# The sum over candidates in two attention layers: five products stored side by side, and one VectorE instruction in place of three

**Profiler page.** How to read it: one execution, slowest core, us unless ns; L and a number is a source line. 1 busy time by engine, 2 the same in 40 slices (tenths; PEclk the granted TensorE clock), 3 DMA queues, 4 the chain that set the end, 5 groups by cost and what they waited for, 6 DMA issues and landing times.

```text
span 8151.9 us, 234950 instructions
## 1 busy us (share of the span) xinstructions
PE 6374.6 (78%) x80590; PEld 5465.5 (67%) x80590; DVE 6089.9 (75%) x21048; ACT 3468.9 (43%) x7642; POOL 5196.1 (64%) x5432
## 2 busy tenths in 40 slices
PE   3666766666775885888878999799989999677776
PEld 2566655656664663555547888698878898566665
DVE  9666664555555997888867888688867888599996
ACT  0222222222222332666644555455545555455554
POOL 1777776777774222777756777577757777476664
PEclk9555555565556886898879999899989999788887
DMA  1100002000001221222211111111111111122221
GB/s 56 59 2 2 2 8 30 16 16 16 16 16 48 48 48 51 38 39 38 38 29 29 29 29 29 25 29 29 29 24 31 29 29 29 39 36 36 35 36 33
DMA packets 492317, 244.72 MB, mean 30 GB/s; under 512 B 267390, under 2 KB 476404, under 8 KB 489267
## 3 DMA queue, kind: packets, MB, share of 16 engines
q1 hardware_dynamic: 319064, 151.94, 8.4%
q0 software_dynamic: 173184, 91.94, 8.1%
HBM read 172.69 MB, written 70.71 MB: 30 GB/s over the span
## 4 chain that ended last, share of the span: by engine, by line
PE 28%; DVE 21%; issue 19%; POOL 17%; DMA 7%; ACT 4%; SPq 2%; DVEq 2%; POOLq 0%; ACTq 0%
PE bank L1670 15%; POOL d_sorted L624 8%; POOL d_slots L624 7%; DVE comb L1280 4%; PE bank L1569 4%; PE bank L1535 3%; DMA d_sorted<-row_st,pos_st 3%; DVE comb L1304 2%; ACT wide L1809 2%; DVE window L1321 2%; PE bank L1648 2%; DMA comb<-d_lo_a 2%; DVE conv L1117 2%; POOL comb L659 1%; SPq L449 1%
## 5 line engine op out<-in xcount | busy, mean ns | idle before, releaser
L649 POOL DMA_INDIRECT rows<-d_tab,idx_st x3321 | 3172.2, 955 | 1478.3 <-issue 882.8
L1882 ACT ACTIVATE conv<-bank 128x512 f32<-128x512 f32 x1476 | 1396.0, 1102 | 728.8 <-PE bank L1648 723.5
L1670 PE MATMUL bank<-comb 128*128 128x160 bf16 x16740 | 1231.0, 234 | 101.9 <-DVE comb L1304 68.9
L1670 PEld LDWEIGHTS bank<-comb 128*128 128x128 bf16 x16740 | 1157.6, 98 | 151.5 <-DVE comb L1304 99.8
L624 POOL DMA_INDIRECT d_sorted<-row_st,pos_st x984 | 944.0, 959 | 339.8 <-issue 305.7
L1569 PE MATMUL bank<-comb,wide 128*128 128x320 bf16 (+1 forms) x7440 | 922.9, 288 | 79.4 <-ACT wide L1814 76.7
L624 POOL DMA_INDIRECT d_slots<-pay_st,pos_st x784 | 757.8, 967 | 251.5 <-issue 251.5
L1569 PEld LDWEIGHTS bank<-comb,wide 128*128 128x128 bf16 x7440 | 681.6, 106 | 305.3 <-issue 77.7
L1462 PE MATMUL bank<-conv 128*128 128x25 f32 x3536 | 854.6, 368 | 0.0
L1462 PEld LDWEIGHTS bank<-conv 128*128 128x128 f32 x3536 | 818.1, 301 | 0.0
L1280 DVE TENSOR_SCALAR comb<-comb,colid 128x384 bf16<-128x384 f16 x1860 | 509.4, 337 | 372.1 <-PE bank L1670 365.6
(11 more groups left out here) (328 smaller groups left out, 12091.2 us busy)
## 6 DMA issues: line engine op xcount, KB each, us to landing
rows<-d_tab,idx_st POOLq DMA_INDIRECT x3321
comb<-d_lo SPq DMA_DIRECT2D x372, 96.0 KB
d_sorted<-comb SPq DMA_DIRECT2D x16, 1107.0 KB
rows<-d_sorted SPq DMA_DIRECT2D x123, 144.0 KB, 2.2
d_blk<-conv SPq DMA_DIRECT2D x246, 66.0 KB
comb<-d_lo_a SPq DMA_DIRECT2D x248, 64.0 KB
d_sorted<-row_st,pos_st POOLq DMA_INDIRECT x984, 2.1
d_slots<-pay_st,pos_st POOLq DMA_INDIRECT x784, 2.1
```

The costliest lines, as they stand in the source:

```text
L649: pool.indirect_dma_start(out=rows[b][:, r * f:(r + 1) * f], out_offset=None, in_=D[f"tab{l}"], in_offset=bass.IndirectOffsetOnAxis(ap=idx ...
L1670: last = mm(spread_x[:, j, :, :], oh[:, k, j * P:(j + 1) * P], xparts[:, part, :, :].rearrange("p (a k) f -> p k a f", k=LO)[:, k, :, :], ...
L1882: last = cp(view[:, i, :, :, :], bank[4 + i][:, :].rearrange("p (j b k) -> p j b k", j=R, k=16), ACT.Copy)
```

**Timings so far.**

| what | value |
|---|---|
| time, median of 3 executions | 8148.0 us (8144.11 to 8153.57) |
| profiled execution: time, span | 8153.81 us, 8151.9 us |
| busy PE / PEld | 6374.6 us (78%) / 5465.5 us (67%) |
| busy DVE | 6089.9 us (75%) |
| busy POOL | 5196.1 us (64%) |
| busy ACT | 3468.9 us (43%) |
| mean granted clock of TensorE | 0.787 of full speed |
| chain that ended last | PE 28%, DVE 21%, issue 19%, POOL 17%, DMA 7% |
| groups of the second layer | 3260 to 4218 us of the span |
| groups of the last layer | 7058 to 8076 us of the span |
| 3400 to 4100 us (second layer) | DVE busy 583.92 us, PE busy 598.45 us; 89 groups |
| 7200 to 8000 us (last layer) | DVE busy 747.05 us, PE busy 628.89 us; 96 groups |

**Reference program.**

```python
def _L1_gnn_ref(x, Wq, Wk, Wv, Wo, edge_index):        # second layer, 4 heads of 8
    src, dst = (edge_index[0], edge_index[1])
    q = (x @ Wq).reshape(N, 4, 8); k = (x @ Wk).reshape(N, 4, 8); v = (x @ Wv).reshape(N, 4, 8)
    scores = einsum('ehd,ehd->eh', q[dst], k[src]) * inv_sqrt_d
    m = segment_max(scores, dst, num_segments=N)
    e = exp(scores - m[dst])
    denom = segment_sum(e, dst, num_segments=N)
    msg = segment_sum(e[:, :, None] * v[src], dst, num_segments=N)
    return x + (msg / maximum(denom, 1e-16)[:, :, None]).reshape(N, 32) @ Wo

def _L3_gnn_ref(x, edge_index, Wq, Wk, Wv, Wout):      # last layer, 4 heads of 32
    sender, receiver = (edge_index[0], edge_index[1])
    s = einsum('hef,hef->eh', Q[:, receiver], K[:, sender]) * scale
    m = segment_max(s, receiver, num_segments=n)
    e = exp(s - m[receiver])
    denom = segment_sum(e, receiver, num_segments=n)
    num = segment_sum(e[..., None] * V[sender], receiver, num_segments=n)
    attn = where(denom > 0, num / denom, 0.0)
    return x + attn.mean(axis=1) @ Wout
```

**Modification.** The products of the five candidates (`a`) and the features (`c`) lie in SBUF as slot, feature, candidate, and no longer as slot, candidate, feature. The product still reads the candidates in PSUM with the feature innermost, so it now writes with a step of five floats (20 bytes). Where three additions followed (two pairs at once, then one pair, then the fifth), one reduction over the innermost axis writes the sums into the slots' rows. The semaphore between the additions goes away.

```diff
-        chosen_a = {l: wide[:, 1920:1920 + n * HI * GF[l]].rearrange("p (j a c) -> p j a c", j=n, c=GF[l]) for l, n in ATTC.items()}
+        chosen_a = {l: wide[:, 1920:1920 + n * HI * GF[l]].rearrange("p (j c a) -> p j c a", j=n, c=GF[l]) for l, n in ATTC.items()}
...
-        s_tree = sem("s_tree"); s_abs = sem("s_abs")
+        s_abs = sem("s_abs")
...
                     if l == 1:
                         for j in range(x):
-                            last = v.tensor_tensor(ch[:, j, :, :], spread_a[l][j],
+                            last = v.tensor_tensor(ch[:, j, :, :].rearrange("p c a -> p a c"), spread_a[l][j],
                                                    hi_sel_a[:, bass.ds(g, 1), XA - x + j, :].rearrange("p g a -> p (g a)").unsqueeze(2).to_broadcast([P, HI, f]), ALU.mult)
                     else:
-                        last = v.tensor_tensor(ch, bank[7][:, 0:x * HI * f].rearrange("p (j a c) -> p j a c", j=x, c=f),
+                        last = v.tensor_tensor(ch.rearrange("p j c a -> p j a c"), bank[7][:, 0:x * HI * f].rearrange("p (j a c) -> p j a c", j=x, c=f),
                                                hi_sel_a[:, bass.ds(g, 1), XA - x:, :].rearrange("p g j a -> p (g j) a").unsqueeze(3).to_broadcast([P, x, HI, f]), ALU.mult)
                     last.then_inc(s_chosen, 1)
                     mine = rows[b][:, (R - x) * f:R * f].rearrange("p (j c) -> p j c", c=f)
                     dve.wait_ge(s_chosen, n)
-                    v.tensor_tensor(ch[:, :, 0:2, :], ch[:, :, 0:2, :], ch[:, :, 2:4, :], ALU.add).then_inc(s_tree, 1)
-                    dve.wait_ge(s_tree, 2 * ((a - 1) * G + g) + 1)
-                    v.tensor_tensor(ch[:, :, 0, :], ch[:, :, 0, :], ch[:, :, 1, :], ALU.add).then_inc(s_tree, 1)
-                    dve.wait_ge(s_tree, 2 * ((a - 1) * G + g) + 2)
-                    v.tensor_tensor(mine, ch[:, :, 0, :], ch[:, :, 4, :], ALU.add).then_inc(s_sel, 1)
+                    v.tensor_reduce(mine, ch, AX.X, ALU.add).then_inc(s_sel, 1)
                     dve.wait_ge(s_sel, n)
```

**Estimate beforehand.** VectorE was taken to set the last layer's pace and share the second's with TensorE. Gains of 18 us (second) and 45 less some 5 (last), about 57 of 8148 us, gave 8092 us, range 8065 to 8155.

**Outcome.** The edit hardly moved the run time (+0.16%).

| | before | after |
|---|---|---|
| time, median of 20 | 8149.33 us (8138.47 to 8161.54) | 8162.91 us (8149.95 to 8178.58) |
| ratio after / before | | 1.0016, 95% interval 1.0010 to 1.0023 |
| busy DVE (profiled execution) | 6089.9 us | 6105.9 us |
| DVE instructions | 21048 | 20556 |
| mean granted clock of TensorE | 0.787 | 0.786 |

The kernel became slower by 13 us (8 to 19), where 57 us faster was forecast. The profiled execution of after, 8149.95 us with a span of 8147.9 us, is the fastest of its twenty, so its span, 4 us under that of before, is not the difference: the medians are. The durations of single instructions can be read from it.

The account below looks back on a forecast made before the run.

Parts of the forecast that it names:

- What bounds the two layers: VectorE sets the last layer's pace, busy 747 of 800 us; in the second it shares this with TensorE.
- the sum of all terms: Both layers: 18 us gained in the second, 45 in the last less some 5, together about 57 of 8148 us.
- some 5 us: Last layer: of the 45 us gained there, some 5 may come back as waits for TensorE.
- The cost of three additions and of one reduction: Per group, second and last layer: additions of 1.01 and 0.79 us go, a reduction of 0.82 and 0.49 us comes.
- The product stays near 0.48 us: Product of candidates and mask, both layers: writing with a step of 20 bytes was expected to leave it near 0.48 us.
- The rival: Product in both layers: strided write costs 0.27 us more each; second loses 34 us, last gains 12, 8170 us; slower 0.14.

**Why the prediction was wrong.**

The main cause: the product of candidates and mask, 320 elements from PSUM, takes 726 ns when it writes with a step of 20 bytes and 479 ns when it writes contiguously. The change bought a cheaper sum with a dearer product. With only the order altered in which the product goes over its operands, so that the step falls on its read of PSUM, the kernel took 8091 us where the change as made took 8154 us on the same chip, and before 8135 us. So the strided write costs 63 us by the medians, of the 91 us by which 369 products of 0.247 us more lengthen VectorE's work, and without it the change is a gain of 45 us (33 to 57).

**What bounds the two layers: right in the main, with too much for the last layer.** The forecast took VectorE to set the pace in the last layer, and to share it with TensorE in the second. With product and sum both contiguous (the sums then add other numbers, the work is the same) the kernel was 53 us faster (40 to 66), where the sum of all terms had given 57. The profiles place it, in single executions. From the first to the last product the second layer took 933 to 937 us with a contiguous write, and 946 to 958 with the code of before: 9 to 25 us less, where 18 were forecast. The last took 984 to 988 us, and 1014 to 1017 before: 26 to 34 us less, where 40 were (45 less 5). In 800 us of the last layer VectorE's waits for TensorE grew from 7.7 to 17.8 us with the step on the read, where the forecast had set some 5 us aside.

**The cost of three additions and of one reduction: right.** Per group 1.01 us (second layer) and 0.79 us (last) of additions and two gaps of 0.035 us went. From reductions of 256 and 1024 elements the forecast worked out 0.82 and 0.49 us for 640 and 320; the profile after shows 0.820 and 0.486.

**The product stays near 0.48 us: wrong, and this is the step that failed.** It was argued from a write with a step of 48 bytes that took 1.05 ns per element, about what a contiguous product takes. That instruction was a `tensor_scalar` with one source in SBUF. By itself, at 320 elements, this form takes 328 ns contiguous and 446 ns with that step: it had paid for its step, from a lower start. It had to be compared with its own contiguous form, which stood in the same view of the same stage before:

```profile
L930 DVE TENSOR_SCALAR conv<-wide 128x984 f32<-128x984 f32 x6 | 4.0, 673 | 0.2
```

Line 930 writes 984 elements contiguously in 673 ns, line 932 writes as many with the step in 1032 ns: the step had cost 53% there. The product went up by 52%. The 1.05 ns was also a whole duration divided by its elements; divided in the same way the contiguous product, 479 ns for 320, has 1.50. The other row, a copy from PSUM with a step of 32 bytes that took 379 ns for 123 elements against 280 for 128 contiguous ones, was nearer: it reads PSUM as the product does, and at 320 elements such a copy took the product's times, 491 ns contiguous and 726 ns with 20 bytes. It was left to a rival, and slower had a chance of 0.14.

The Trainium skill, "VectorE: DVE Perf Modes", section "Why PSUM operands drop a tier", has fp32 operations with a PSUM operand at the slowest of the rates. The same page, section "The perf-mode tier table (the rule you actually need)", has single-source fp32 operations from SBUF at twice the rate of an fp32 `tensor_tensor`. This case's trace agrees on which is faster: alone on VectorE, a contiguous copy of 320 floats took 327 ns from SBUF and 491 ns from PSUM, and the product took 492 ns from SBUF.

The Trainium skill's "Advanced Engine Details and Errata", section "SBUF Cachelines", says that SBUF has lines of 16 bytes, that at least two accesses in a row must fall into one line for full speed, and that another line on each access is penalised. With VectorE alone the products agree for writes: steps of 4 and 8 bytes took 491 and 492 ns, 12 bytes 580, and 16, 20 and 48 bytes 718, 726 and 710. A step of 80 bytes took 821 ns, and why it is dearer than the others stays open. The size of the price at 20 bytes, 0.74 ns per element on top of 1.04, is from the runs.

**The sum, with this term put right.** In the second layer two products cost 0.49 us more and the sum 0.26 us less, 0.23 us more on VectorE for each of 123 groups: 28 us if all of it shows. In the last, one product costs 0.24 us more and the sum 0.37 us less: 16 us less. Together 12 us more, where 13 (8 to 19) and, on another chip, 19 us (12 to 27) were measured. With the change in the second layer alone the kernel was 19 us slower (11 to 27), with the change in the last alone 19 us faster (11 to 26). The two terms have the right sign and size, but their sum comes near the measured time in part by luck: the single layers as measured sum to nothing.

**The rival: right in cause and sign, somewhat too large.** The forecast named as its strongest rival a strided write that costs twice, with 0.27 us more on each product, so 0.75 us; it was 0.726. Its time of 8170 us lay 7 us above the measured one. It took all of the second layer's loss as showing, and with the change in that layer alone about two thirds do. Part of that loss falls on TensorE, which may start the next candidates only after both products: in the profiles its weight loads waited for them 36 times for 26.5 us after, and 5 times for 9.0 us before; with the step on the read it was once, for 1.5 us.

**What stays open.** The two layers taken singly sum to no difference (give or take 0.14%), and the change in both was 0.16 and 0.24% slower. That difference isn't explained. It does not show in the profiles of the second layer, which took 963 to 964 us with both changed and 972 with its change alone; the last took 1005 to 1010 and 1004 us. Nor is it shown that the 19 us gained with the last layer's change alone arose there. The profiled execution of that kernel had a span 29 us shorter than that of before, of which 13 us lay between the products of the last layer; 12 us lay between those of the second and 6.5 us ahead of them, where the code is the same.

**What to carry to other kernels.**

Price a strided access by the same instruction form, contiguous against strided, with the same number of sources and the same memory; the time per element of another form misled here. When a layout has to be turned between a product and a reduction, put the step on the product's PSUM read and write SBUF contiguously: here that was free (479 ns against 726 ns). An instruction count is no measure either: 492 instructions fewer left VectorE busy for 16 us more.

**What the runs showed of the hardware.**

- VectorE alone, fp32 product of 320 elements from PSUM, by step of the write to SBUF: 491 ns (4 bytes), 492 (8), 580 (12), 718 (16), 726 (20), 710 (48), 821 (80), 692 (128). With the source in SBUF it took 492 and 728 ns for 4 and 20 bytes.
- The same product reading PSUM with a step of 256 bytes and writing contiguously: 491 ns, and 479 and 480 ns in the full kernel. The Trainium skill, "Advanced Engine Details and Errata", section "PSUM Cachelines", warns of slow matmuls for such patterns; VectorE's read of PSUM paid nothing here, and no run here shows TensorE's.
- A step costs single-source operations from SBUF too: a `tensor_scalar` of 320 floats went from 328 to 446 ns with 48 bytes, a copy from 327 to 464 ns with 20.
- A reduction pays for a step on its read of SBUF: five neighbours, 320 elements to 64, took 486 ns, and 692 ns with the five 256 bytes apart.
